# Folding of feature groups from stage 8, larger folds at stages 8 and 9, and work moved between ScalarE, SyncE and VectorE

**Profiler page.** How to read it: one execution, slowest core, us unless ns; L and a number is a source line. 1 busy time by engine, 2 the same in 40 slices (tenths; PEclk the granted TensorE clock), 3 DMA queues, 4 the chain that set the end, 5 groups by cost and what they waited for, 6 DMA issues and landing times.

```text
span 212.9 us, 4264 instructions
## 1 busy us (share of the span) xinstructions
PE 206.3 (97%) x1256; PEld 88.3 (41%) x1256; DVE 160.3 (75%) x164; ACT 145.8 (68%) x1057; POOL 121.7 (57%) x128
## 2 busy tenths in 40 slices
PE   7899998999999999999998999999999999999994
PEld 2355543344552535434332443554335333333441
DVE  0687638788889798999997997999998999801000
ACT  0564412149999899999970499999999996801313
POOL 4787777777777777878787768778213241100000
PEclk9999999999999999999999999999999999999999
DMA  5556986837566137499999999999896889600000
GB/s 161 165 176 171 314 252 192 305 82 227 124 149 203 28 84 217 92 192 264 238 276 235 217 272 202 202 225 220 160 197 135 164 172 200 125 0 0 0 0 0
DMA packets 14943, 35.33 MB, mean 166 GB/s; under 512 B 4173, under 2 KB 4433, under 8 KB 14793
## 3 DMA queue, kind: packets, MB, share of 16 engines
q0 software_dynamic: 7104, 17.83, 41.9%
q1 hardware_dynamic: 6152, 15.05, 22.7%
q10 hardware_dynamic: 1664, 2.18, 3.3%
HBM read 16.18 MB, written 0.00 MB: 76 GB/s over the span
## 4 chain that ended last, share of the span: by engine, by line
PE 72%; DVE 8%; issue 8%; DMA 6%; POOL 2%; ACT 2%; ACTq 1%; DVEq 0%
PE u_ps L899 21%; PE z_ps L931 11%; PE u_ps L883 9%; PE u_ps L607 7%; DMA prod<-prod 6%; DVE prod L821 6%; PE u_ps L854 5%; PE u_ps L894 4%; PE t_ps L863 3%; PE u_ps L944 2%; PE t_ps L830 2%; DVE early L821 2%; PE u_ps L846 2%; PE z_ps L854 2%; PE u_ps L889 2%
## 5 line engine op out<-in xcount | busy, mean ns | idle before, releaser
L750 ACT ACTIVATE early<-early 128x64 f32<-128x64 f32 x512 | 122.4, 242 | 12.8 <-DVE early L821 12.8
L750 ACT ACTIVATION_READ_ACCUMULATOR early<-early 128x1 f32 x512 | 96.6, 189 | 0.0
L900 PE MATMUL u_ps<-factor,k_sb 64*128 64x512 f32 x160 | 79.1, 613 | 0.0
L899 PE MATMUL u_ps<-factor,k_sb 64*128 64x512 f32 x160 | 78.7, 610 | 0.2 <-DVE early L821 0.2
L690 POOL DMA_INDIRECT gathered<-in_tbl,ids_sb x64 | 62.5, 976 | 19.5 <-issue 19.5
L821 DVE TENSOR_TENSOR prod<-u_ps,split 128x1024 f32<-128x1024 f32 x56 | 64.9, 1216 | 2.7 <-PE u_ps L900 2.6
L821 DVE TENSOR_TENSOR prod<-u_ps,factor 128x1024 f32<-128x1024 f32 x36 | 42.0, 1218 | 8.3 <-PE u_ps L900 6.9
L899 PEld LDWEIGHTS u_ps<-factor,k_sb 64*128 64x128 f32 x160 | 26.7, 185 | 44.5 <-issue 41.5
L698 POOL DMA_DIRECT2D prod<-prod x28 | 26.2, 935 | 28.7 <-DVE prod L821 28.5
L690 POOL DMA_INDIRECT quads<-in_tbl,ids_sb x32 | 33.3, 1040 | 12.0 <-issue 9.4
L821 DVE TENSOR_TENSOR early<-u_ps,quads 128x1024 f32<-128x1024 f32 x32 | 37.6, 1215 | 0.0
(11 more groups left out here) (52 smaller groups left out, 134.3 us busy)
## 6 DMA issues: line engine op xcount, KB each, us to landing
prod<-prod POOLq DMA_DIRECT2D x28, 512.0 KB, 5.3
k_sb<-in_kern SPq DMA_DIRECT2D x9, 768.0 KB, 5.9
split<-factor SPq DMA_DIRECT2D x48, 64.0 KB, 6.8
prod<-in_tbl ACTq DMA_DIRECT2D x8, 224.0 KB
early<-in_hot_ids SPq DMA_DIRECT2D x4, 256.0 KB, 4.5
swapped<-factor SPq DMA_DIRECT2D x8, 128.0 KB, 6.7
w_sb<-in_w SPq DMA_DIRECT2D x1, 1024.0 KB, 7.4
gathered<-in_tbl,ids_sb POOLq DMA_INDIRECT x64
```

The lines of the kernel that those rows point to most:

```text
L750: last = act.activation(one, one, ACT.Copy, accum_out=batch_z[:, 2 * (w % 2) + t, z:z + 1])
L899: pe.matmul(u[:, 0, :], k[0:E, :], factor[0:E, J, :], start=True, stop=True)
L900: last = pe.matmul(u[:, 1, :], k[E:P, :], factor[E:P, J, :], start=True, stop=True)
```

**Timings so far.**

| | before |
|---|---|
| time, median of 3 runs | 215.23 us (214.93 to 216.0) |
| time of the profiled execution | 214.7 us |
| its span | 212.9 us |
| granted TensorE clock | 1.0 |
| TensorE busy | 206.3 us (97%) |
| VectorE busy | 160.3 us (75%) |
| ScalarE busy | 145.8 us (68%) |
| GpSimd busy | 121.7 us (57%) |

**Task.**

```python
x = stack([tbl_f[ids[:, f]] for f in range(32)], axis=1)     # 512 x 32 x 64
p, q = x[:, row_idx, :], x[:, col_idx, :]                    # the 496 pairs, i < j
z = einsum('bpe,fpe,bpf->bp', p, kernel, q)                  # kernel: 64 x 496 x 64
h = concatenate([z, dense_ctx], axis=1)                      # 512 x 512
h = maximum(h @ W_top1 + b_top1, 0)
h = maximum(h @ W_top2 + b_top2, 0)
y = h @ W_top3                                               # 512 x 1
```

**Modification.** Groups of two fields' pairs are folded from stage 8 on (before: from stage 9, with one group of stage 9 left whole), so 8 blocks move from pair rounds to folded ones. Folded rounds whose first block is of stage 8 or 9 are accumulated by one DMA of 1 MB, the later ones by two of 512 KB as before. ScalarE runs one small activation before its first real one, SyncE issues the tables of the second hot stage, and ScalarE copies the first two banks. The planner puts in one turn at a time where it put in all that had landed.

```diff
--- before.py
+++ after.py
@@ -38,8 +38,8 @@
 TURN_US, COPY_US = 0.7, 0.8
 BLOCK_US, SUM_US, SWITCH_US, PRODUCT_US, SIGNAL_US = 0.86, 0.86, 0.17, 1.15, 0.2
 FIRST_WARM, HALF_WARM = 20, 12
-REDUCE_US, BANK_US = 3.85, 0.7
-FOLD_US, FOLDED_US, FOLD_LATE_US = 1.25, 6.5, 1.5
+REDUCE_US = 3.85
+FOLD_US, FOLDED_US, FOLD_LATE_US = 1.25, (8.0, 6.5), 1.5
 BURST_BLOCKS = 4
 NEVER = 1e9
 
@@ -50,8 +50,9 @@
 BATCH_FROM = {(4, 5): 6, (6, 7): 12}
 
 UNITS_BACK = {5: [((4, 5), 0)], 6: [((4, 5), 1)]}
-FOLD_FROM = 9
-WHOLE = [((6, 7), 9)]
+FOLD_FROM = 8
+HALVES_FROM = 10
+WHOLE = []
 
 RESTS = {b[1]: (a, b) for a, b in zip(QUADS[::2], QUADS[1::2])}
 FOLD_QUADS = [q for q in QUADS if q not in ROW_QUADS and q != QUADS[-1]] + [(6, 7)]
@@ -122,7 +123,7 @@
                 single.append([Block("next" if q[1] == J else "pairs", q[0], J)])
         if J in RESTS:
             single.append([Block("rest", J, J)])
-        if J >= FOLD_FROM:
+        if J >= FOLD_FROM - 1:
             late += single
             count = (early + len(late)) // 4 * 4 - early
             single, late = late[:count], late[count:]
@@ -197,6 +198,11 @@
     return out
 
 
+def fold_parts(r):
+
+    return 2 if blocks()[r.blocks[0]].J >= HALVES_FROM else 1
+
+
 def last_of_bank(g):
     return g + 1 == len(rounds()) or rounds()[g + 1].bank != rounds()[g].bank
 
@@ -305,8 +311,9 @@
         (g, part), begin = folds.pop(0)
         pool = max(pool, begin) + FOLD_US
         pool_steps.append(("fold", (g, part)))
-        if part:
-            ready[g] = folded[g] = pool + FOLDED_US
+        parts = fold_parts(all_rounds[g])
+        if part == parts - 1:
+            ready[g] = folded[g] = pool + FOLDED_US[parts - 1]
 
     def pool_until(until):
         while True:
@@ -333,12 +340,13 @@
             act = turned[J] = max(act, pe) + COPY_US
 
     def turn_landed():
+
         pool_until(pe)
-        while todo and landed.get(todo[0], NEVER) <= pe:
+        if todo and landed.get(todo[0], NEVER) <= pe:
             turn()
 
     def add_sum():
-        nonlocal pe, dve, copied
+        nonlocal pe, act, copied
         g = pending.pop(0)
         while g not in ready:
             fold()
@@ -346,8 +354,10 @@
         pe = max(pe, can_begin(g)) + SUM_US
         summed.append(g)
         if last_of_bank(g):
-            steps.append(("bank", all_rounds[g].bank))
-            dve = copied = max(dve, pe) + BANK_US
+            if all_rounds[g].bank < NBANK - 2:
+                act_until(pe)
+                act_steps.append(("bank", all_rounds[g].bank))
+                act = copied = max(act, pe) + COPY_US
 
     def can_begin(g):
 
@@ -403,8 +413,10 @@
             batches += 1
         else:
             g = round_at[n]
-            if all_rounds[g].folded and block[n].half:
-                folds.append(((g, all_rounds[g].blocks.index(n) // 2), product[n] + FOLD_LATE_US))
+            if all_rounds[g].folded:
+                part, left = divmod(all_rounds[g].blocks.index(n) + 1, 4 // fold_parts(all_rounds[g]))
+                if not left:
+                    folds.append(((g, part - 1), product[n] + FOLD_LATE_US))
             if n == all_rounds[g].blocks[-1]:
                 fresh.append(g)
                 if not all_rounds[g].folded:
@@ -475,6 +487,7 @@
         ident = sb("ident", [P, P])
         zeros = sb("zeros", [P, B], BF16)
         y_sb = sb("y_sb", [P, P])
+        warm_sb = sb("warm_sb", [P, 1])
         hot_rows = sb("hot_rows", [P, HOT_CHUNKS])
 
         nh = 2 * len(HOT_STAGES)
@@ -578,7 +591,7 @@
                 if what == "sum":
                     eng.wait_ge(summed, g + 1)
                 else:
-                    eng.wait_ge(folded[g], 2 * 16)
+                    eng.wait_ge(folded[g], fold_parts(all_rounds[g]) * 16)
 
         def wait_front(eng, i):
 
@@ -588,6 +601,13 @@
                 eng.wait_ge(warmed, 1)
             elif i >= 2:
                 eng.wait_ge(high_done, i - 1)
+
+        def load_tables(eng, i):
+
+            for h in range(2 * i, 2 * i + 2):
+                t = tables[order[2 * HOT_STAGES[i] + h % 2]].rearrange("(p c) e -> p (c e)", c=HOT_CHUNKS)
+                eng.dma_start(t_raw[0:112, h, :], t[0:112]).then_inc(t_in[h], 16)
+                eng.dma_start(t_raw[112:HOT_ROWS, h, :], t[112:HOT_ROWS]).then_inc(t_in[h], 16)
 
 
         last_u, before_u, first_u = ((len(block) - 1 - i) % NU for i in range(NU))
@@ -648,6 +668,8 @@
             for i in range(len(HOT_STAGES)):
                 wait_front(sp, i)
                 load_hot_ids(i)
+                if i == 1:
+                    load_tables(sp, i)
             wait_front(sp, len(HOT_STAGES))
             for c in range(EARLY_CHUNKS):
                 load_chunk(c)
@@ -694,18 +716,15 @@
                 elif what == "fold":
                     g, part = n
                     r = all_rounds[g]
-                    pool.wait_ge(prod_ready, r.blocks[2 * part + 1] + 1)
-                    pool.dma_start(prod[:, r.slot % SLOTS, 2 * part:2 * part + 2, :],
-                                   prod[:, r.other % SLOTS, 2 * part:2 * part + 2, :],
+                    parts = fold_parts(r)
+                    size = STRIPS // parts
+                    some = slice(part * size, (part + 1) * size)
+                    pool.wait_ge(prod_ready, r.blocks[4 // parts * (part + 1) - 1] + 1)
+                    pool.dma_start(prod[:, r.slot % SLOTS, some, :], prod[:, r.other % SLOTS, some, :],
                                    accum_op=ALU.add).then_inc(folded[g], 16)
 
         @block_ctx.scalar
         def _(act):
-            def load_table(h):
-                t = tables[order[2 * HOT_STAGES[h // 2] + h % 2]].rearrange("(p c) e -> p (c e)", c=HOT_CHUNKS)
-                act.dma_start(t_raw[0:112, h, :], t[0:112]).then_inc(t_in[h], 16)
-                act.dma_start(t_raw[112:HOT_ROWS, h, :], t[112:HOT_ROWS]).then_inc(t_in[h], 16)
-
             def low_out(i):
 
                 act.wait_ge(turned, i + 1)
@@ -719,18 +738,17 @@
                             1.0 if w else 256.0).then_inc(bytes_ready, 1)
 
             act.dma_start(hot_rows[:, :], hot_rows_d).then_inc(hot_rows_in, 16)
-            for i in range(2):
-                wait_front(act, i)
-                load_table(2 * i)
-                load_table(2 * i + 1)
+            load_tables(act, 0)
+
+            act.wait_ge(zeros_ready, 1)
+            act.mul(warm_sb[:, :], zeros[:, 0:1], 1.0)
             for i in range(len(HOT_STAGES)):
                 bytes_of(i)
                 if i >= 1:
                     low_out(i - 1)
                 if i + 2 < len(HOT_STAGES):
                     wait_front(act, i + 2)
-                    load_table(2 * i + 4)
-                    load_table(2 * i + 5)
+                    load_tables(act, i + 2)
             act.dma_start(ident[:, :], ident_d).then_inc(const_in, 16)
             act.dma_start(sel_sb[:, :], sel).then_inc(const_in, 16)
             low_out(len(HOT_STAGES) - 1)
@@ -750,6 +768,9 @@
                         last = act.activation(one, one, ACT.Copy, accum_out=batch_z[:, 2 * (w % 2) + t, z:z + 1])
                     if quarter == 3:
                         last.then_inc(reduced, 1)
+                elif what == "bank":
+                    act.wait_ge(summed, 1 + max(g for g, r in enumerate(all_rounds) if r.bank == n))
+                    act.copy(z_sb[:, n, :], z_ps[:, :]).then_inc(z_ready, 1)
                 elif what == "batch":
                     act.wait_ge(batch_turned, 1)
                     act.copy(z_sb[:, NBANK - 1, :], t_ps[:, :]).then_inc(batch_ready, 1)
@@ -786,11 +807,7 @@
                     join(i - 1)
             join(len(HOT_STAGES) - 1)
             for what, n in steps:
-                if what == "bank":
-                    g = max(g for g, r in enumerate(all_rounds) if r.bank == n)
-                    dve.wait_ge(summed, g + 1)
-                    dve.tensor_copy(z_sb[:, n, :], z_ps[:, :]).then_inc(z_ready, 1)
-                elif what == "block":
+                if what == "block":
                     kind, m, J, half = block[n]
                     dve.wait_ge(u_ready, n + 1)
                     if kind == "batch":
@@ -819,6 +836,8 @@
                     if kind != "rest":
                         by = by.to_broadcast([P, 2, B])
                     dve.tensor_tensor(to, u_ps[n % NU][:, :, :], by, ALU.mult).then_inc(prod_ready, 1)
+            dve.wait_ge(summed, len(all_rounds))
+            dve.tensor_copy(z_sb[:, NBANK - 2, :], z_ps[:, :]).then_inc(z_ready, 1)
 
         @block_ctx.tensor
         def _(pe):
@@ -920,7 +939,7 @@
                     if n == 0:
                         pe.wait_ge(x_ready, len(HOT_STAGES))
                     if r.folded:
-                        pe.wait_ge(folded[n], 2 * 16)
+                        pe.wait_ge(folded[n], fold_parts(r) * 16)
                     else:
                         pe.wait_ge(prod_ready, r.blocks[-1] + 1)
```

**Outcome.** New time over old: 1.0124, so slower.

The changed kernel takes 218.7 us where the kernel before takes 215.5 us in the same comparison, a ratio of 1.0124 with a 95% interval of 1.0088 to 1.0161: slower by 1.2%. The profiled execution took 218.88 us with a span of 217.1 us, against 214.7 and 212.9 us before.

The account below looks back on a forecast made before the run. TensorE and VectorE were taken to share the bound where the change acts. Front 0.6, folding 1.0 and bank copies 1.2 sum to minus 2.8 us, cut to 2.5 for overlap: likeliest 212.7 us, range 210.4 to 215.6.

Parts of the forecast that it names:

- The folding: From stage 8, 30 sums instead of 32 take 2.05 us of work from TensorE; half counted, minus 1.0 us.
- The way to a slower kernel: 2 MB more accumulation where DMA is full; late folds and lookups, stalled slots or turns: about 217.5 us; slower 0.14.
- The front: Before the low-half products, TensorE's 0.61 us idle goes with an early table load, kept by later stages: minus 0.6 us.
- The bank copies: Two of three 0.68 us bank copies leave nearly full VectorE for ScalarE: minus 1.2 us out of 1.37.

**Why the prediction was wrong.**

The main cause of the slowdown is the load of the extra folds on the DMA engines. Folding from stage 8 turned four pair rounds into two folded ones and added 2.1 MB of accumulation (GpSimd's queue moved 19.93 MB instead of 17.83), from 76 us on. The engines, which had free time until 90 us (a busy share of 0.56 from 80 to 90 us), were full from 80 us (1.04), folds and lookups landed later, and TensorE and VectorE, which were 2.3 us ahead, lost 7.1 us within 12 products, the largest piece of it a wait of 2.84 us for a fold. The same kernel with the same instructions, but a quarter of the bytes in the three 1 MB folds, took 212.9 us instead of 218.7; with half of the bytes it took 213.6 us; with the folding taken back 214.3 us; and the kernel before with nothing but the folding took 219.9 us.

**The folding (minus 1.0 us was forecast).** The step that failed is that this term had only the saved sums in it. The count was right: 240 records of sums instead of 256, and the lead did grow, to 2.3 us at the 54th product. But the two more folds were priced at zero in the sum, and named only as a way to a slower kernel. The rows read beforehand had the DMA engines at 1.05 and 1.00 from 90 to 150 us. At the 229 GB/s that the changed kernel's DMA engines moved from 80 to 120 us, 2.1 MB take 9.2 us of all 16 engines (2.1 MB / 229 GB/s), an estimate of the work that was added. It isn't the loss itself: the busy share from 60 to 90 us rose from 0.47 to 0.68, so that by these shares some 6.3 us of the added DMA time (0.21 of 30 us, an estimate) went into time that was free before, and the loss came only where a fold that had been issued earlier landed later than before. The way to a slower kernel was named rightly in its first half (DMA full, folds and lookups land later, about 217.5 us, with a chance of 0.14 for slower by over 0.5%). Its last link was another in this kernel: not product slots or turns stalled, but two sums that waited for their folds (2.84 and 0.65 us). A turn stalled only in two of the variants, by 4.40 us with the folding alone and by 1.91 us with all folds in halves.

**The front (minus 0.6 us).** The prediction had ScalarE's table load out of the way of the low-half products, and the gain kept by the stages behind. The first half holds, and it is worth nothing at the end. The table is loaded early, and TensorE's idle time before the low-half products is gone. The lines of the changed kernel's timeline, where before the load began at 7.96 us and the products at 10.37 us:

```profile
3.13 1.28 ACT L744 ACT_TABLE_LOAD   x1 [3.13 <-issue]
...
10.33 3.62 PE L873 MATMUL u_ps<-prod 125*64 125x512 bf16 x32
```

In this execution the products start at 10.33 us, hardly before the 10.37 us of before, since the 20 warm-up products ahead of them took 7.46 us instead of 6.72 us. In the kernel that moves two sums, whose front is the same, the warm-up took 6.83 us and the products started at 9.70 us, 0.67 us earlier than before; with the folding taken back, again with the same front, they started at 10.13 us, 0.24 us earlier, behind a warm-up of 6.70 us. So the size of the term isn't settled. At the 5th product the lead is 1.1 us, mostly because one turn, before which TensorE waited 0.73 us, now stands behind it instead of ahead of it. But at the 9th nothing of it is left, in any kernel: at the third turn behind the front TensorE waits 1.00 us for lookups (the changed kernel's timeline):

```profile
41.36 0.63 PE L882 MATMUL t_ps<-ident,quads 128*128 128x128 f32 x4 [1.00 <-DMA quads<-in_tbl,ids_sb]
```

GpSimd issues the lookups one after another from 3 us on, untouched by the change, and they bound this stretch as closely as TensorE did. The step that failed is "the following stages should keep it"; only the stages picked with one-hot matrices were looked at, and not the first turn that needs the lookups. The load itself is of the size that the Trainium skill gives, in "ScalarE: Activation LUTs", section "What ACT_TABLE_LOAD costs": 1283 ns; the trace agrees with 1.28 us.

**The bank copies (minus 1.2 us).** Two copies of 0.68 us leave VectorE, and each was to be worth nearly its length. Half of that was there. With the folding taken back the products end at the same times as before behind the place of the first copy (the 66th at 115.1 us in both), so that one bought next to nothing. At the second the gain appears (VectorE's timeline, first before, then with the folding taken back):

```profile
147.75 0.68 DVE L792 COPY z_sb<-z_ps 128x512 f32<-128x512 f32 x1
148.35 2.35 DVE L821 TENSOR_TENSOR early<-u_ps,quads 128x1024 f32<-128x1024 f32 x2
```

```profile
147.69 2.35 DVE L838 TENSOR_TENSOR early<-u_ps,quads 128x1024 f32<-128x1024 f32 x2
```

The product behind it starts 0.66 us earlier, of which 0.13 us were there ahead of the copy, and the last one still ends 0.6 us earlier (185.0 against 185.6 us). The copies were not tried alone; in the time, front, copies and the spacing of the turns together gave a ratio of 0.9979 (0.9949 to 1.001).

**The order of the sums.** With the two sums that wait put back to their old places the kernel took 218.6 us: that these two came too early in the order isn't the cause. Nor is it the size of one DMA: with all folds in halves the kernel took 219.0 us, and the longest wait had moved from a fold to a turn.

**What to carry to other kernels.**

When an operation is moved from an engine to DMA, enter the DMA engines in the sum like any other engine: bytes divided by the rate in the stretch where they land, compared with the free share there and just ahead of it. If that share is used up, expect transfers to land later, and look for the first instruction that waits for one. The sum says that there is a danger, not how large the loss is: here 9.2 us of added DMA work became 3.2 us in the time, and with half of the bytes in the three 1 MB folds nothing was lost against the kernel before. While the DMA engines were behind, moving two sums or splitting the folds only moved the idle time; taking bytes away removed it. And follow a gain in the front to the first wait for an engine that the change doesn't touch, here the lookups at 41 us.

**What the runs showed of the hardware.**

- The DMA engines were at a share of 1.05 in the changed kernel from 80 to 120 us while they moved 229 GB/s, most of it accumulation within SBUF. The Trainium skill, in "DMA: Bandwidth & Descriptors", section "Specifications", gives 435 GB/s as the ceiling of the fabric; this mixture of accumulating DMAs, lookups and loads came to about half of that, and no run here separates the kinds.
- Under that load the time from issue to landing of a 512 KB accumulation had a median of 13.3 us, with 16.0 us as the longest. In the same stretch before it was 10.3 us, and over the whole kernel before 5.3 us.
- Behind a wait for a DMA TensorE can be slow for a while. After 2.84 us of idle time at 105 us its granted clock was 0.85 on average from 110 to 120 us, and its first passes started 0.85 us apart instead of 0.43, which is 1.2 instead of 2.4 GHz. With a quarter of the bytes the wait at 41 us was 1.96 us, and the passes behind it were slow as well (1.06 us instead of 0.59 each). What this costs isn't separated here: the changed kernel with two sums moved later kept a clock of 1.00 from 100 to 120 us, with waits of 1.36 and 1.62 us, and took as long.
